# Step lists of their own for the first and last three iterations of a software-pipelined attention phase, and weight splits shared by VectorE and ScalarE

## The diff under test

Each engine gets three more lists for iterations -1, 0 and 1, and three for 32, 33 and 34; `steps_of` picks the list. The full iterations keep their list. In iteration -1 VectorE quantises its piece of the FFN weights, sums `h0` and takes its statistics before it makes the low parts of the weights Wqk, Wv and Wo, whose high parts ScalarE now makes ahead of its first iteration; GpSimd does `root` before `patches lo`. TensorE's wait for all four weight splits moves from the start of iteration 0 to its first `qk`. The two PSUM banks `linA` and `linB` now alternate over the steps that are really run, counted once by `psum_uses`, where before a step's place in the full list chose its bank.

```diff
 ]
+PE_FIRST = [
+    [("tok", 12)],
+    [("xnT", 0), ("xnT", 1), ("qk", 0), ("qk", 1), ("tok", 1), ("qk", 2), ("v", 0), ("qk", 3), ("tok", 5), ("v", 1),
+     ("tok", 6), ("v", 2)],
+    [("max", 2, 0, 2), ("max", 2, 2, 2), ("xnT", 0), ("tok", 1), ("max", 0, 0, 8), ("xnT", 1), ("tok", 2),
+     ("max", 1, 0, 4), ("qk", 0), ("max", 1, 4, 4), ("tok", 1), ("qk", 1), ("max", 2, 6, 2), ("tok", 1), ("qk", 2),
+     ("max", 2, 4, 2), ("qk", 3), ("tok", 1), ("max", 0, 8, 8), ("tok", 1), ("neg", 0), ("tok", 1),
+     ("max", 2, 12, 2), ("max", 2, 10, 2), ("tok", 1), ("max", 1, 12, 4), ("tok", 1), ("exp", 0, 2), ("v", 0),
+     ("max", 2, 14, 2), ("exp", 0, 3), ("tok", 2), ("exp", 0, 0), ("max", 1, 8, 4), ("exp", 0, 1), ("v", 1),
+     ("max", 2, 8, 2), ("exp", 1, 1), ("attend", 0, 0), ("attend", 0, 1), ("attend", 0, 2), ("exp", 1, 0),
+     ("neg", 1), ("exp", 1, 3), ("v", 2), ("exp", 1, 2)],
+]
+PE_LAST = [
+    [("max", 2, 2, 2), ("max", 1, 4, 4), ("exp", 2, 3), ("max", 0, 0, 8), ("exp", 3, 0), ("max", 2, 6, 2),
+     ("attend", 1, 0), ("exp", 2, 2), ("max", 2, 0, 2), ("exp", 3, 1), ("attend", 1, 1), ("max", 2, 4, 2),
+     ("exp", 3, 3), ("max", 1, 0, 4), ("attend", 1, 2), ("exp", 2, 0), ("max", 1, 12, 4), ("exp", 2, 1), ("neg", 0),
+     ("max", 0, 8, 8), ("exp", 3, 2), ("attend", 2, 0), ("attend", 2, 1), ("max", 2, 14, 2), ("attend", 2, 2),
+     ("max", 2, 12, 2), ("attend", 3, 0), ("exp", 0, 0), ("max", 2, 8, 2), ("exp", 0, 1), ("attend", 3, 1),
+     ("attend", 3, 2), ("max", 2, 10, 2), ("exp", 0, 2), ("turn", 0), ("turn", 1), ("max", 1, 8, 4), ("exp", 0, 3),
+     ("attend", 0, 0), ("turn", 2), ("attend", 0, 1), ("attend", 0, 2), ("exp", 1, 2), ("neg", 1), ("turnback", 0),
+     ("turnback", 1), ("exp", 1, 3), ("exp", 1, 0), ("proj", 0), ("exp", 1, 1), ("proj", 1)],
+    [("exp", 2, 3), ("exp", 2, 0), ("exp", 2, 1), ("exp", 3, 0), ("attend", 1, 0), ("attend", 1, 1),
+     ("attend", 1, 2), ("exp", 3, 3), ("exp", 2, 2), ("exp", 3, 1), ("attend", 2, 0), ("attend", 2, 1),
+     ("attend", 2, 2), ("exp", 3, 2), ("attend", 3, 0), ("attend", 3, 1), ("attend", 3, 2), ("turn", 0),
+     ("turn", 1), ("turn", 2), ("turnback", 0), ("turnback", 1), ("proj", 0), ("proj", 1)],
+    [],
+]
+PE_ORDER = (PE_STEPS, PE_FIRST, PE_LAST)
...
+DVE_FIRST = [
+    [("w", 0), ("w", 1), ("w", 2), ("w", 3), ("w", 4), ("w", 5), ("w", 6), ("patches",), ("w", 7), ("h0",),
+     ("w", 8), ("weights low",)],
+    [("xnT", 0), ("xnT", 1), ("v", 0), ("w", 0), ("w", 1), ("v", 1), ("w", 2), ("w", 3), ("w", 4), ("w", 5),
+     ("w", 6), ("w", 7), ("patches",), ("w", 8), ("h0",), ("v", 2)],
+    [("max", 2, 0, 2), ("max", 2, 2, 2), ("w", 0), ("max", 0, 0, 8), ("xnT", 0), ("xnT", 1), ("max", 1, 0, 4),
+     ("w", 1), ("w", 2), ("w", 3), ("max", 1, 4, 4), ("w", 4), ("max", 2, 6, 2), ("max", 2, 4, 2), ("max", 0, 8, 8),
+     ("w", 5), ("max", 2, 12, 2), ("max", 2, 10, 2), ("max", 1, 12, 4), ("w", 6), ("w", 7), ("max", 2, 14, 2),
+     ("patches",), ("v", 0), ("max", 1, 8, 4), ("w", 8), ("max", 2, 8, 2), ("h0",), ("v", 1), ("v", 2)],
+]
+DVE_LAST = [
+    [("max", 2, 2, 2), ("x2 stats",), ("max", 1, 4, 4), ("max", 0, 0, 8), ("max", 2, 6, 2), ("max", 2, 0, 2),
+     ("max", 2, 4, 2), ("max", 1, 0, 4), ("max", 1, 12, 4), ("x2 scale",), ("max", 0, 8, 8), ("x2 y",),
+     ("max", 2, 14, 2), ("max", 2, 12, 2), ("x2 t",), ("max", 2, 8, 2), ("x2 q",), ("max", 2, 10, 2), ("turn", 0),
+     ("max", 1, 8, 4), ("turn", 1), ("turn", 2), ("turnback", 0), ("turnback", 1), ("proj", 0), ("proj", 1)],
+    [("x2 stats",), ("x2 scale",), ("x2 y",), ("x2 t",), ("x2 q",), ("turn", 0), ("turn", 1), ("turn", 2),
+     ("turnback", 0), ("turnback", 1), ("proj", 0), ("proj", 1)],
+    [("x2 stats",), ("x2 scale",), ("x2 y",), ("x2 t",), ("x2 q",)],
+]
+DVE_ORDER = (DVE_STEPS, DVE_FIRST, DVE_LAST)
...
+ACT_FIRST = [
+    [("xn",)],
+    [("xnT", 0), ("xnT", 1), ("qk", 0), ("qk", 1), ("qk", 2), ("part 1", 0), ("qk", 3), ("part 1", 1), ("xn",)],
+    [("xnT", 0), ("xnT", 1), ("qk", 0), ("qk", 1), ("qk", 2), ("part 1", 0), ("neg", 0), ("qk", 3), ("part 1", 1),
+     ("exp", 0, 2), ("exp", 0, 3), ("exp", 0, 0), ("exp", 0, 1), ("exp", 1, 1), ("attend", 0, 2), ("exp", 1, 0),
+     ("neg", 1), ("exp", 1, 3), ("exp", 1, 2), ("xn",)],
+]
...
+POOL_FIRST = [
+    [("root",), ("patches lo",)],
+    [("rest", 0), ("last", 0), ("rest", 1), ("last", 1), ("patches lo",), ("root",)],
+    [("h0b",), ("rest", 0), ("neg", 0), ("last", 0), ("rest", 1), ("last", 1), ("exp", 0, 2), ("exp", 0, 3),
+     ("exp", 0, 0), ("exp", 0, 1), ("neg", 1), ("patches lo",), ("exp", 1, 1), ("root",), ("exp", 1, 0),
+     ("exp", 1, 3), ("exp", 1, 2)],
+]
...
+SP_FIRST = [
+    [("text",), ("patches in",), ("piece in",), ("piece out",)],
+    [("piece in",), ("patches in",), ("text",), ("stack", 0, 0), ("stack", 1, 0), ("stack", 0, 2), ("stack", 1, 2),
+     ("stack", 2, 2), ("stack", 2, 0), ("piece out",)],
+    [("patches in",), ("piece in",), ("stack", 0, 0), ("text",), ("neg out", 0), ("stack", 1, 0), ("stack", 2, 2),
+     ("stack", 2, 0), ("stack", 0, 2), ("stack", 1, 2), ("piece out",), ("neg out", 1)],
+]
+SP_LAST = [
+    [("neg out", 0), ("neg out", 1), ("x2 store",), ("h1 store",)],
+    [("x2 store",), ("h1 store",)],
+    [("x2 store",)],
+]
+SP_ORDER = (SP_STEPS, SP_FIRST, SP_LAST)
+
...
+def steps_of(orders, k):
+
+    main, first, last = orders
+    at = first[k.it + 1] if k.it < 2 else last[k.it - k.n_images] if k.it >= k.n_images else main
+    return [step for step in at if active(step, k)]
+
+
+def of_kind(k, kind, wanted):
+    return [step for step in steps_of(PE_ORDER, k) if step[0] == kind and wanted(step)]
+
+
...
-def psum_use(step):
+def psum_of(step):
     if step[0] == "neg" or (step[0] == "attend" and step[2] == 0):
         return ATTP
     if step[0] in LIN_KINDS:
-        return LIN + sum(s[0] in LIN_KINDS for s in PE_STEPS[:PE_STEPS.index(step)]) % 2
+        return LIN
     return None
 
 
-class Uses:
-
-
-    def __init__(self, k):
-        self.k = k
-
-    @staticmethod
-    def count(steps, buffer, k):
-        return sum(psum_use(s) == buffer and active(s, k) for s in steps)
-
-    def before(self, buffer):
-
-        def of(it):
-            return Uses.count(PE_STEPS, buffer, Iteration(it, it % 2, it // 2, self.k.n_images or 8))
-
-        if isinstance(self.k.it, int):
-            return sum(of(it) for it in range(self.k.it))
-        return of(0) + of(1) + (self.k.it - 2) * of(2)
-
-    def at(self, step):
-        buffer = psum_use(step)
-        return self.before(buffer) + Uses.count(PE_STEPS[:PE_STEPS.index(step)], buffer, self.k)
+def psum_uses(n_images):
+
+    uses, counts, linear = {}, [0] * (LIN + 2), 0
+    for it in range(-1, n_images + 3):
+        for step in steps_of(PE_ORDER, Iteration(it, it % 2, it // 2, n_images)):
+            buffer = psum_of(step)
+            if buffer is None:
+                continue
+            if buffer == LIN:
+                buffer, linear = LIN + linear % 2, linear + 1
+            uses[it, step] = buffer, counts[buffer]
+            counts[buffer] += 1
+    return uses
 
...
-            for i, (w, hi, lo) in enumerate(((wtok, wtok_hi, wtok_lo), (wqk, wqk_hi, wqk_lo), (wv, wv_hi, wv_lo),
-                                             (wo, wo_hi, wo_lo))):
-                dve.wait_ge(*((wtok_in, 16) if i == 0 else (const_in, 16 * 7)))
-                dve.tensor_copy(hi[:], w).then_inc(hi_done, 1)
-                dve.wait_ge(hi_done, i + 1)
-                take_lo(dve, lo[:], w, hi[:]).then_inc(weights_split, 1)
-                if i == 0:
-                    patches_high(0, 1)
+            dve.wait_ge(wtok_in, 16)
+            dve.tensor_copy(wtok_hi[:], wtok).then_inc(wtok_hi_done, 1)
+            dve.wait_ge(wtok_hi_done, 1)
+            take_lo(dve, wtok_lo[:], wtok, wtok_hi[:]).then_inc(weights_split, 1)
+            patches_high(0, 1)
+
+            def weights_low():
+                for i, (w, hi, lo) in enumerate(((wqk, wqk_hi, wqk_lo), (wv, wv_hi, wv_lo), (wo, wo_hi, wo_lo))):
+                    dve.wait_ge(weights_hi_done, i + 1)
+                    take_lo(dve, lo[:], w, hi[:]).then_inc(weights_split, 1)
 
...
+                    if n < 0:
+                        dve.wait_ge(const_in, 16 * 7)
...
+            for w, hi in ((wqk, wqk_hi), (wv, wv_hi), (wo, wo_hi)):
+                act.activation(hi[:], w, ACT.Copy).then_inc(weights_hi_done, 1)
...
                     if t == 0:
+                        pe.wait_ge(weights_split, 4)
...
-                if isinstance(n, int) and n == 0:
-                    pe.wait_ge(weights_split, 4)
-                for step in PE_STEPS:
-                    if not active(step, k):
-                        continue
+                for step in steps_of(PE_ORDER, k):
                     if step[0] == "max":
```

More of the change, by code:

```diff
@@ L174 @@
 ]
+ACT_FIRST = [
[5 more added lines that the diff above has]
+]
+ACT_LAST = [
```

(92 more changed lines are left out.)

12 lines of the change are left out of this document (4 added, 8 removed).

## What the kernel has to compute

```python
def reference(x, txt, ...):
    h = patches(x) @ Wtok.T + btok              # 32 images, 196 patches of 768 values -> 256
    h = concatenate([h, txt], axis=1)           # with 128 text rows: 324 rows of 256
    h = h + attention(layernorm(h))             # 16 heads of 16, causal, softmax, output projection
    h = h + ffn(layernorm(h))                   # ffn: gate/up 256 -> 704, silu, down 704 -> 256,
    return h                                    # all operands FP4 quantised in blocks of 16
```

## Baseline

| | us |
|---|---|
| median of 3 runs | 1709.15 (1708.68 to 1710.63) |
| the profiled execution, its own time | 1710.89 |
| span of its trace | 1709.2 |
| TensorE busy over the span | 1607.7 (94%) |
| TensorE weight load busy | 1352.1 (79%) |
| VectorE busy | 1419.2 (83%) |
| ScalarE busy | 936.9 (55%) |
| GpSimd busy | 906.7 (53%) |

### One profiled run, no edit

How to read it: one execution, slowest core, us unless ns; L and a number is a source line. 1 busy time by engine, 2 the same in 40 slices (tenths; PEclk the granted TensorE clock), 3 DMA queues, 4 the chain that set the end, 5 groups by cost and what they waited for, 6 DMA issues and landing times. The chain is left out here.

```text
span 1709.2 us, 38177 instructions
## 1 busy us (share of the span) xinstructions
PE 1607.7 (94%) x14471; PEld 1352.1 (79%) x14471; DVE 1419.2 (83%) x2868; ACT 936.9 (55%) x1712; POOL 906.7 (53%) x1436
## 2 busy tenths in 40 slices
PE   4799999999999999999999998639999999999998
PEld 4687788788788878878878875428999999999997
DVE  5578888888888888888888887429999999999997
ACT  2366676676677677667667665323443443443442
POOL 5567767777777776776776765302222222222222
PEclk9899999999999999999999998759999999999999
DMA  3424424334333333333333432121112112112111
GB/s 127 112 77 129 119 89 126 112 100 119 117 103 112 117 108 108 116 114 103 117 118 100 120 90 66 32 71 51 59 57 63 59 57 62 59 57 63 58 57 47
DMA packets 139612, 152.52 MB, mean 89 GB/s; under 512 B 19238, under 2 KB 134566, under 8 KB 139430
## 3 DMA queue, kind: packets, MB, share of 16 engines
q1 hardware_dynamic: 139430, 150.08, 29.4%
HBM read 51.32 MB, written 34.01 MB: 50 GB/s over the span
## 5 line engine op out<-in xcount | busy, mean ns | idle before, releaser
L701 DVE TENSOR_REDUCE maxima<-maxp 128x2 f32<-128x648 f32 (+2 forms) x448 | 382.6, 854 | 134.3 <-PE maxp L1017 129.7
L895 ACT ACTIVATE probs<-expp 128x648 f32<-128x648 f32 (+2 forms) x512 | 336.9, 658 | 181.7 <-PE expp L1044 175.8
L575 POOL TENSOR_SCALAR_AFFINE_SELECT probs<-probs 128x256 f32<-128x256 f32 (+2 forms) x512 | 236.7, 471 | 211.4 <-ACT probs L895 211.4
L1014 PE MATMUL maxp<-kst,qst 96*128 96x324 bf16 (+2 forms) x1536 | 247.3, 252 | 25.2 <-DVE maxima L701 18.1
L1264 POOL TENSOR_TENSOR hq<-q_b,scale_b 128x64 f32<-128x64 f32 x81 | 23.7, 293 | 423.2 <-DVE q_b L1324 423.2
L1044 PE MATMUL expp<-qst,kst 99*128 99x324 bf16 (+2 forms) x1536 | 219.1, 252 | 8.8 <-ACT probs L895 8.2
L1017 PE MATMUL maxp<-mask_qk,identb 128*128 128x128 bf16 (+2 forms) x896 | 212.8, 245 | 0.0
L1014 PEld LDWEIGHTS maxp<-kst,qst 96*128 96x128 bf16 (+1 forms) x1536 | 129.9, 103 | 84.4 <-DVE maxima L701 45.1
L62 PE MATMUL gu<-wgu_hi,xqT_hi 128*128 128x512 f32 (+1 forms) x486 | 191.5, 394 | 2.0 <-DVE xqT_lo L1279 2.0
L63 PE MATMUL gu<-wgu_lo,xqT_hi 128*128 128x512 f32 (+1 forms) x486 | 183.5, 378 | 0.0
L64 PE MATMUL gu<-wgu_hi,xqT_lo 128*128 128x512 f32 (+1 forms) x486 | 183.3, 377 | 0.0
(11 more groups left out here) (200 smaller groups left out, 4389.4 us busy)
## 6 DMA issues: line engine op xcount, KB each, us to landing
qst<-parts SPq DMA_DIRECT2D x192, 162.0 KB, 3.0
kst<-parts SPq DMA_DIRECT2D x192, 162.0 KB, 2.7
patches<-in_xT SPq DMA_DIRECT2D x32, 588.0 KB, 4.4
xq<-xq_dram SPq DMA_DIRECT2D x81, 128.0 KB, 2.0
res<-h_dram SPq DMA_DIRECT2D x81, 128.0 KB, 2.2
out_rows<-ot SPq DMA_DIRECT2D x81, 128.0 KB, 1.7
h_dram<-h_rows SPq DMA_DIRECT2D x32, 256.0 KB
xq_dram<-x_n SPq DMA_DIRECT2D x32, 256.0 KB
```

Source lines behind the costliest of these rows:

```text
L575: pool.affine_select(out=at, in_=at, compare_op=ALU.is_ge, fill=0.0, base=0, pattern=[[0, nh], [1, rows]], channel_multiplier=-1).then_inc ...
L701: dve.tensor_reduce(maxima[half][0:rows, c, h:h + nh].rearrange("p (a h) -> p a h", a=2), src, AX.X, ALU.max).then_inc(maxp_free, 1)
L895: act.activation(dst, expp[0:rows, 0:banks, 0:per * w], ACT.Exp, scale=SCALE).then_inc(expp_free, 1)
L1014: pe.matmul(maxp[0:rows, a, x * w:(x + 1) * w], qst[other][0:ROWS, h, q0:w], kst[other][0:ROWS, h, 0:w], start=x == 0, stop=False, skip_gr ...
```

## A guess before measuring

TensorE was taken to bound the unchanged full iterations, single dependences the two ends of phase A. Terms 4 + 1 + 4 + 3 = 12 us off 1709 gave about 1697 us, range 1690 to 1703.

## On the chip

Run time stayed within half a per cent, down by 0.18%.

| | before | changed |
|---|---|---|
| median, us (17 runs each) | 1709.47 (1707.04 to 1712.0) | 1705.96 (1705.18 to 1709.49) |
| ratio | | 0.9982, 95% interval 0.9975 to 0.9989 |
| profiled execution, its own time | 1710.89 | 1709.49 |
| span of its trace | 1709.2 | 1707.8 |

The change saves 3.5 us, 0.18%; 12 us were forecast.

A forecast was written before the change was run, and what follows sets the result against it.

The forecast's parts named there:

- 7 of the 12 us: End of phase A: 4 us saved in iteration 32 by exponentials and 3 us in iteration 33 by an attend block.
- The transposes of xn come 5.5 us earlier: Beginning: with weight splits behind h0 and the table loaded early, transposes start near 25.5 us instead of 31.0.
- 4 us of it reach the first row maximum of iteration 1: Beginning: qk steps wait for each other at a low clock, so 4 us of the earlier start is kept there.
- its new order gives 1 us: Iteration 1: its own new order of steps is priced at 1 us.
- Exponentials between the maxima save 4 us in iteration 32: Iteration 32: an exponential behind each row maximum fills TensorE's waits of up to 1.17 us; 4 of some 32 us.
- the forecast's own window of 25 us: Iteration 32: TensorE is busy 21.2 of 25 us at a granted clock of 0.80, waiting repeatedly for row maxima.
- An attend block moved between exponentials saves 3 us in iteration 33: Iteration 33: two attend blocks of 2.19 us follow the last exponential; moving one between exponentials saves 3 us.
- Iteration 34 keeps its length: End of phase A: iteration 34, like the FFN phase, is forecast to keep its length.
- The rival named in the forecast: TensorE stands before single exponentials or maxima, clock falls; end costs some 6 us more, 1712 us; no own chance given.

## Afterwards

### Why the prediction was wrong

The kernel became 3.5 us faster (1709.47 to 1705.96, ratio 0.9982), not 12 us. The direction was right, the size was not. The main cause is at the end of phase A, where 7 of the 12 us were forecast. Exponentials placed between the row maxima did not fill TensorE's waits for them: over the maxima of iteration 32 TensorE waited 4.8 us in both traces with the old order, and 4.2 to 4.5 us in five traces with the new one. Iterations 32 and 33 together took 59.9 us with the old order and 59.3 to 61.7 with the new one. The second cause is TensorE's granted clock. In the trace of the changed kernel it stood at 0.66 through the row maxima of iteration 32 (0.81 before) and at 0.63 through the qk steps of iteration 0 (1.00 before). With matmuls added in TensorE's idle time, so that the clock stayed at 1.00, the first row maximum of iteration 1 came at 44.2 us instead of 46.9, and the maxima of iteration 32 took 24.4 us instead of 29.7; with the latter alone the kernel took 1702.88 us. But the clock does not explain the missing 7 us: with the same added matmuls iterations 32 and 33 took 56.0 us with the new order and 55.7 with the old one.

**The transposes of xn come 5.5 us earlier: 3.7 us.** The splits behind the h0 sum and the early table load worked as said (the sum began at 19.98 instead of 23.50 us; forecast 19.4). But the three low parts, now behind the sum, run beside GpSimd's four small operations of the layernorm, which took 3.35 us instead of 1.57. Held back until these were done, the low parts left them at 1.5 us and the transposes began at 25.5 us, the forecast number. That agreement is in part luck: the sum was 0.6 us late, and GpSimd began its four operations 0.6 us sooner behind it (2.3 us instead of 2.9), as it no longer splits the patches first, which the forecast did not count. And then VectorE's low part of Wqk took 3.73 us instead of 1.22 beside GpSimd's patch split, so that the first qk matmul came no earlier (29.8 us in both). The Trainium skill (SBUF — State Buffer, section "SBUF: two separate sides") says that VectorE instructions with two SBUF inputs and GpSimd instructions that read SBUF take turns at one pair of ports, held for the whole instruction. The trace agrees with it: these VectorE operations have two SBUF inputs; GpSimd's first operation began at 22.29 us and ended at 23.47, as VectorE's of 22.21 to 23.43 ended; and VectorE's delay of 2.5 us is near the 2.72 us of GpSimd's patch split, which began before it.

**4 us of it reach the first row maximum of iteration 1, and its new order gives 1 us: 2.1 us in the two traces, 3.0 us in the medians.** With the new beginning and the old end the kernel took 1706.48 us, against 1709.5 of the kernel before beside it. The first row maximum came at 49.0 and 50.3 us in two traces with the old beginning, and at 46.1 to 47.1 in five with the new one and no matmuls added there. From there to the first row maximum of iteration 32 it took 997.2 to 997.6 us in eight of nine traces (996.5 in the other), so what is gained at the beginning is kept. This step failed by its size. The forecast noted a low clock and took 1.5 us off for it; the qk steps took 8.1 us instead of 4.6, 3.5 us more (6.8 to 7.7 us in four other traces). In the kernel before, embedding matmuls ran from 26.6 us while xn was being made, and the clock was back at 1.00 when the transposes came at 31.0; in the other trace with this beginning it came back only between 35 and 36 us. In the changed kernel TensorE does nothing from 17.6 to 27.3 us and starts on the critical work at the low level. Its last qk matmul ends at 37.9 us, as before (37.8). What was gained lies behind it: GpSimd now ends the third bf16 part of the first half of Q and K before it turns to the second half, and is done with both at 42.7 instead of 44.6 us. With a clock of 1.00 through the transposes and the qk steps it was 16.5 us from the transposes to the first row maximum with the new order (27.7 to 44.2) and 18.0 with the old one (31.0 to 49.0), so the new order gave 1.5 us, where 1 was forecast.

**Exponentials between the maxima save 4 us in iteration 32: to its last h1 sum it took 1.1 to 4.6 us more in the traces.** This is the step that failed in its mechanism. The waits of TensorE for row maxima were read as time that another order could fill. But the old order already had exponentials in 10 of the 13 gaps between its 14 maxima, and the new one has an exponential or an attend block in 12; the wait for maxima fell only from 4.8 to between 4.2 and 4.5 us. TensorE also stood idle for only 3.8 us in the forecast's own window of 25 us, and for 5.8 us in the whole stretch of 32.1 us, so 4 us asked for most of its idle time to be filled. The rest is the clock: a window that takes 27 us with busy 21.3 at a clock of 0.81 is in good part a window at a low clock, and with the clock held at 1.00 the old order takes 24.7 us for the maxima and the new one 24.4. The new order begins with maxima that wait on VectorE for 0.93, 1.33 and 0.54 us between 1044.4 and 1049.1 us; TensorE was busy 1.75 us of the four from 1044, and the clock fell by 1050 and stayed down to about 1070. In the old order TensorE was busy 2.14 us of the four from 1046, and the clock fell near 1057 and was back at 1068. With the new order and no matmuls added in it, five traces gave 26.2 to 29.7 us for these maxima; with the old order two gave 27.0. That the new order lowers the clock is thus likely, but not shown. Besides, the new order puts the last exponentials between the turning back and the projection, so that h1 comes 6.9 to 7.0 us behind the last maximum instead of 5.1, in all traces. The Trainium skill (TensorE: Matmul & The Clock Gate, section "Part 1: The HAM clock gate") says that the chip judges TensorE's activity on a schedule of its own that does not start over with a kernel, so that the moment of a change varies between executions. The spread of 26.2 to 29.7 us for one order of steps agrees with that, and so do the two traces with the old beginning, whose clocks rose some 5 us apart; no run here isolates it.

**An attend block moved between exponentials saves 3 us in iteration 33: 2.7 us in the two traces, about half of that at like clocks.** The window fell from 27.8 to 25.1 us while its clock rose from 0.63 to 0.69. Between traces of nearly one clock it fell by 1.7 us (27.8 at 0.63, 26.1 at 0.61) and, with iteration 32 at full clock, by 1.3 us (25.9 at 0.74, 24.6 at 0.72). The window also begins 1.8 us later behind the last maximum than before. So it has to be read together with iteration 32, and there nothing is left of it.

**Iteration 34 keeps its length: it became 2.0 us shorter** (1.6 to 2.0 in all traces). Missed. The new list of SyncE issues the store of the quantised rows ahead of the store of h1. Before, that store was issued at 1107.31, behind the h1 store that waits for the projection, and ScalarE had to wait for it before it could write the next normalised rows into the same buffer (they began at 1111.54 us, released by the store, though GpSimd's shift was done at 1109.54). Now it is issued at 1098.78, and they began at 1109.26, released by GpSimd's shift. ScalarE's first line of that step, before and changed:

```profile
1111.54 1.58 ACT L902 ACTIVATE x_n<-h_rows,x_shift,x_rstd 128x256 f32<-128x256 f32 x3 [10.04 <-DMA xq_dram<-x_n]
```

```profile
1109.26 1.58 ACT L1020 ACTIVATE x_n<-h_rows,x_shift,x_rstd 128x256 f32<-128x256 f32 x3 [8.49 <-POOL x_shift L716]
```

So the whole end, from the first row maximum of iteration 32 to the last quantising operation, took 72.0 and 71.7 us in the traces with the old order and 69.5 to 71.9 in those with the new one. That is between 0.2 us more and 2.5 us less, with the 1.6 to 2.0 us of the store in it. In the medians the beginning has most of the gain. With the old order at the end the kernel took 1706.48 us (ratio 0.9981, 0.9972 to 0.999); with the old beginning and the new end 1708.13 us (0.9992, 0.9983 to 1.0001). The rival named in the forecast, that TensorE stands before single exponentials or maxima and that its clock falls more often and swallows the gain, saw the low clock. But it priced the end at 6 us more, which no trace shows, and the kernel became faster.

What stays open: what the new order of iteration 32 gives at full clock without added matmuls; the clock of iteration 33, which was 0.61 to 0.74 in all traces and was not held in any; how often the clock falls early in iteration 32 over many executions of the changed kernel, since only a few have a trace; and the new alternation of the banks `linA` and `linB`, which every run but the kernel before had.

### What to carry to other kernels

A wait in a trace is time that another order can fill only if the old order left it empty. Before pricing it, list what already stands in the gaps, and add up the idle time of the window, as that is all that a reordering can fill. Where a reordering at the head or the tail of a pipeline removes a dependence, ask what TensorE does in the time that is left empty. Work placed behind an idle stretch is to be priced at the lower clock, as the rows at that clock show it (a 128x324 product matmul every 0.27 us against 0.15), and filler work that looks useless in the old order may be what kept the clock up. Look at more than one trace of each kernel, as the same steps ran at different clocks in different executions. A few added matmuls on resident tiles into an idle bank are a cheap probe of this, and here also the better kernel: 32 of them gave 3.1 us (five executions), nearly as much as the whole change. With the old order at the end the same 32 gave 1.1 us (1706.48 to 1705.36), which the intervals do not resolve.

### What the runs showed of the hardware

Instructions of VectorE and GpSimd that ran at the same time took longer in three pairs at the beginning: GpSimd's 128x3 sum took 1.18 us beside VectorE's weight split and 0.19 us without; VectorE's 128x1024 subtraction took 3.73 us beside GpSimd's 128x1176 subtraction and 1.22 us without; VectorE's tensor_scalar operations on 128x128 took 2.10 and 2.25 us while GpSimd wrote a large memset, and 0.23 us in the kernel before, where the memset had ended. The first pair was taken apart by a run that held VectorE back; in the other two the companion instruction is the likely cause, but no run took it away alone. ScalarE's copies of the same weights took 1.06, 0.61 and 0.61 us beside the memsets, where VectorE's took 3.62, 1.63 and 1.84.

The granted clock did not follow the steps alone. With the same beginning, embedding matmuls ran from 26.6 us in two traces, and the clock rose to 1.00 between 30 and 31 us in one and between 35 and 36 us in the other. At the low level TensorE started a 128x324 matmul every 0.27 us, at the high one every 0.15 us.
